# Stacking the heads of a graph attention kernel in pairs, with half of adj_t loaded behind them

### Which function is being tuned?

```python
# 512 targets, 512 neighbours, D = 128, 8 heads of 16; adj is 0/1, about 3% ones
msg = h_neigh[None, :, :] + E[adj]
q = (x @ Wq.T + bq).reshape(512, 8, 16)
k = (msg @ Wk.T + bk).reshape(512, 512, 8, 16)
v = (msg @ Wv.T + bv).reshape(512, 512, 8, 16)
scores = einsum('bhd,bnhd->bhn', q, k) / sqrt(16)
scores = where(adj[:, None, :] == 0, -1e9, scores)
attn = where(adj[:, None, :] == 0, 0, softmax(scores, axis=-1))
out = einsum('bhn,bnhd->bhd', attn, v).reshape(512, 128)
return layernorm(x + out @ Wo.T + bo)
```

### What was edited?

The four heads of a group become two pairs: 24 stacking transfers of 64 KB instead of 12 of 128 KB. SyncE issues blocks 0, 1, 3 of the first two pairs and all six blocks of the last two; GpSimd issues blocks 2 and 5, ScalarE block 4, of the first two. `adj_cols` is loaded by chunks: 0 and 2 ahead of the stacks, 1 and 3 behind the second pair's. Value chunks 0 and 1 are projected right behind the keys. Two matmuls on idle data stand ahead of row tile 6. ScalarE takes the first key part before the second query part, and a bias tile of each of ScalarE and VectorE stands later.

```diff
@@ -33,6 +33,12 @@
 N_GROUPS = N_HEADS // GROUP
 LANE = PARTS // GROUP
 
+PAIR = 2
+N_PAIRS = N_HEADS // PAIR
+
+FIRST_PAIRS = 2
+BY_SP = ((0, 1, 3), (0, 1, 3), (0, 1, 2, 3, 4, 5), (0, 1, 2, 3, 4, 5))
+
 BLOCK_PARTS = ((0, 0), (0, 1), (1, 0), (1, 1), (0, 2), (2, 0))
 SCORE_ROWS = len(BLOCK_PARTS) * D_HEAD
 SHIFTED_ROWS = SCORE_ROWS + 2
@@ -45,6 +51,7 @@
 
 
 WARM_START = 6
+WARM_STACKS = 2
 MASK_BIAS = -float(2 ** 30)
 NEG_MAX_CEILING = float(2 ** 29)
 SCORE_SCALE = float(D_HEAD) ** -0.5
@@ -65,8 +72,8 @@
 COPY_AFTER = 28
 TURN_FIRST_AT = 4
 
-VALUES_AFTER = (12, 14, 16)
-VALUES_COPY_AFTER = 10
+VALUES_AFTER = (13, 17)
+VALUES_COPY_AFTER = 12
 MAX_ROWS_AFTER = 1
 ROW_BANKS = 3
 COL_BANKS = 3
@@ -170,7 +177,7 @@
         k_loaded = sem("k_loaded")
         v_loaded = sem("v_loaded")
         adj_rows_loaded = [sem(f"adj_rows_loaded_{t}") for t in range(TILES)]
-        adj_cols_loaded = sem("adj_cols_loaded")
+        adj_cols_loaded = [sem(f"adj_cols_loaded_{c}") for c in range(CHUNKS)]
         eye_loaded = sem("eye_loaded")
         bv_loaded = sem("bv_loaded")
         resid_loaded = sem("resid_loaded")
@@ -189,8 +196,9 @@
         mask_bias_ready = sem("mask_bias_ready")
         bias_cols_by_act = sem("bias_cols_by_act")
         idle_ready = sem("idle_ready")
-        stacked = [sem(f"stacked_{g}") for g in range(N_GROUPS)]
-        stacked_by_pool = [sem(f"stacked_by_pool_{g}") for g in range(N_GROUPS)]
+        stacked_by_sp = [sem(f"stacked_by_sp_{pair}") for pair in range(N_PAIRS)]
+        stacked_by_pool = [sem(f"stacked_by_pool_{pair}") for pair in range(FIRST_PAIRS)]
+        stacked_by_act = [sem(f"stacked_by_act_{pair}") for pair in range(FIRST_PAIRS)]
         ones_ready = sem("ones_ready")
         ones_row_ready = sem("ones_row_ready")
         value_ones_ready = sem("value_ones_ready")
@@ -226,13 +234,13 @@
         edges_kept_by_dve = sem("edges_kept_by_dve")
         stored = sem("stored")
 
-        def stack(eng, g, b, done):
+        def stack(eng, pair, b, done):
 
 
             q_slot, k_slot = BLOCK_PARTS[b][0], 3 + BLOCK_PARTS[b][1]
 
-            eng.dma_start(stacks[b:SCORE_ROWS:len(BLOCK_PARTS), GROUP * g:GROUP * (g + 1), :, :],
-                          parts[g:PARTS:N_GROUPS, q_slot:k_slot + 1:k_slot - q_slot, :]).then_inc(done, 16)
+            eng.dma_start(stacks[b:SCORE_ROWS:len(BLOCK_PARTS), PAIR * pair:PAIR * (pair + 1), :, :],
+                          parts[pair:PARTS:N_PAIRS, q_slot:k_slot + 1:k_slot - q_slot, :]).then_inc(done, 16)
 
         block = ctx.enter_context(nc.Block())
@@ -243,21 +251,26 @@
             sp.dma_start(bv_row[:], bv).then_inc(bv_loaded, 16)
             for t in range(TILES):
                 sp.dma_start(adj_rows[:, t, :], adj[t * PARTS:(t + 1) * PARTS, :]).then_inc(adj_rows_loaded[t], 16)
-            sp.dma_start(adj_cols[:], adj_t.rearrange("(c p) t -> p c t", p=PARTS)).then_inc(adj_cols_loaded, 16)
-
-            for g in range(N_GROUPS):
-                if g == 0:
-                    sp.wait_ge(q_parts_ready, 1)
-                    sp.wait_ge(k_parts_ready, 1)
-                stack(sp, g, 0, stacked[g])
-                if g == 0:
-                    sp.wait_ge(k_parts_ready, 2)
-                    sp.wait_ge(q_parts_ready, 2)
-                stack(sp, g, 1, stacked[g])
-                stack(sp, g, 3, stacked[g])
-                if g == 0:
-                    sp.wait_ge(k_parts_ready, 3)
-                stack(sp, g, 4, stacked[g])
+            def load_cols(c):
+                sp.dma_start(adj_cols[:, c, :], adj_t[c * PARTS:(c + 1) * PARTS, :]).then_inc(adj_cols_loaded[c], 16)
+
+            load_cols(0)
+            load_cols(2)
+            for pair in range(N_PAIRS):
+                for b in BY_SP[pair]:
+                    if pair == 0 and b == 0:
+                        sp.wait_ge(q_parts_ready, 1)
+                        sp.wait_ge(k_parts_ready, 1)
+                    if pair == 0 and b == 1:
+                        sp.wait_ge(k_parts_ready, 2)
+                        sp.wait_ge(q_parts_ready, 2)
+                    if pair == 1 and b == 0:
+                        sp.wait_ge(k_parts_ready, 3)
+                        sp.wait_ge(q_parts_ready, 3)
+                    stack(sp, pair, b, stacked_by_sp[pair])
+                if pair == 1:
+                    load_cols(1)
+                    load_cols(3)
             sp.dma_start(x_rows[:], x.rearrange("(t p) d -> p t d", p=PARTS)).then_inc(resid_loaded, 16)
             sp.dma_start(bo_all[:], bo.to_broadcast([PARTS, D])).then_inc(resid_loaded, 16)
             for half in range(2):
@@ -281,18 +294,19 @@
             pool.wait_ge(q_whole_ready, 1)
             nc.gpsimd.tensor_scalar(q_first[:, 1, :], q_whole[:], of_head[1], None,
                                     ALU.mult).then_inc(q_first_by_pool, 1)
-            for g in range(N_GROUPS):
-                if g == 0:
+            for pair in range(FIRST_PAIRS):
+                if pair == 0:
                     pool.wait_ge(q_parts_ready, 2)
                     pool.wait_ge(k_parts_ready, 1)
-                stack(pool, g, 2, stacked_by_pool[g])
-                if g == 0:
+                stack(pool, pair, 2, stacked_by_pool[pair])
+                if pair == 0:
                     pool.wait_ge(q_parts_ready, 3)
-                stack(pool, g, 5, stacked_by_pool[g])
-
-            pool.wait_ge(adj_cols_loaded, 16)
+                stack(pool, pair, 5, stacked_by_pool[pair])
+
             for n, s in enumerate(POOL_TILES):
                 h, c = divmod(s, CHUNKS)
+                if h == 0:
+                    pool.wait_ge(adj_cols_loaded[c], 16)
                 words = probs[:, h, c, :].bitcast(i32)
                 pool.wait_ge(exps_done, s + 1)
                 if n:
@@ -309,7 +323,7 @@
             def keep_warm(ps, n):
 
                 for _ in range(n):
-                    nc.tensor.matmul(ps[:], idle[:, 0:PARTS], idle[:], start=True, stop=True)
+                    nc.tensor.matmul(ps, idle[:, 0:PARTS], idle[:], start=True, stop=True)
 
             def cut(ps, part, ready, n, done):
@@ -317,11 +331,16 @@
                 nc.tensor.matmul(ps, minus_identity[:], part, start=False, stop=True,
                                  skip_group_check=True).then_inc(done, 1)
 
+            def whole_pair(pair):
+                pe.wait_ge(stacked_by_sp[pair], 16 * len(BY_SP[pair]))
+                if pair < FIRST_PAIRS:
+                    pe.wait_ge(stacked_by_pool[pair], 16 * 2)
+                    pe.wait_ge(stacked_by_act[pair], 16)
+
             def row_tile(i):
                 h, t = divmod(i, TILES)
-                if i in (FIRST_TILES, GROUP * TILES):
-                    pe.wait_ge(stacked[h // GROUP], 16 * 4)
-                    pe.wait_ge(stacked_by_pool[h // GROUP], 16 * 2)
+                if i == FIRST_TILES or h >= PAIR and i % (PAIR * TILES) == 0:
+                    whole_pair(h // PAIR)
                 if i >= ROW_BANKS:
                     pe.wait_ge(rows_maxed, i - ROW_BANKS + 1)
                 cols = slice(t * PARTS, (t + 1) * PARTS)
@@ -362,8 +381,7 @@
                     pe.wait_ge(max_rows_ready, h + 1)
                 if s == 0:
                     pe.wait_ge(ones_ready, 1)
-                    pe.wait_ge(stacked[0], 16 * 4)
-                    pe.wait_ge(stacked_by_pool[0], 16 * 2)
+                    whole_pair(0)
                     pe.wait_ge(q_parts_ready, 3)
                     pe.wait_ge(k_parts_ready, 3)
                 if s == CHUNKS:
@@ -431,14 +449,15 @@
 
             q_ps, k_ps = col_ps[:, 2, :], col_ps[:, 1, :]
             pe.wait_ge(idle_ready, 1)
-            keep_warm(misc_ps, WARM_START)
+            keep_warm(misc_ps[:], WARM_START)
             pe.wait_ge(q_loaded, 16)
             nc.tensor.matmul(q_ps, wq_t, x_t, start=True, stop=True).then_inc(q_projected, 1)
             pe.wait_ge(msg_ready, 1)
             nc.tensor.matmul(k_ps, wk_t, msg_t[:], start=True, stop=True).then_inc(k_projected, 1)
+            project_values(0)
+            project_values(1)
             pe.wait_ge(identity_ready, 1)
             cut(q_ps, parts[:, 0, :], q_parts_ready, 1, q_cut)
-            project_values(0)
             pe.wait_ge(q_first_by_dve, 1)
             pe.wait_ge(k_whole_ready, 1)
             row_tile(0)
@@ -449,6 +468,8 @@
 
             n_tiles = N_HEADS * TILES
             for i in range(2, LEAD - 1):
+                if i == FIRST_TILES:
+                    keep_warm(col_ps[:, 0, :], WARM_STACKS)
                 row_tile(i)
                 if i == TURN_FIRST_AT:
                     turn_max(0)
@@ -466,7 +487,7 @@
                 if s + LEAD - 1 < n_tiles:
                     row_tile(s + LEAD - 1)
                     if s + LEAD - 1 in VALUES_AFTER:
-                        project_values(1 + VALUES_AFTER.index(s + LEAD - 1))
+                        project_values(2 + VALUES_AFTER.index(s + LEAD - 1))
```

(31 more changed lines are left out.)

### Where does the old version spend its time?

How to read it: one execution, slowest core, us unless ns; L and a number is a source line. 1 busy time by engine, 2 the same in 40 slices (tenths; PEclk the granted TensorE clock), 3 DMA queues, 4 the chain that set the end, 5 groups by cost and what they waited for, 6 DMA issues and landing times.

```text
span 57.5 us, 876 instructions
## 1 busy us (share of the span) xinstructions
PE 46.9 (81%) x268; PEld 20.0 (35%) x268; DVE 39.8 (69%) x111; ACT 32.9 (57%) x60; POOL 31.1 (54%) x32
## 2 busy tenths in 40 slices
PE   1999879998719499999988999989999699989000
PEld 0342155441103145635223232332213467468000
DVE  2003896869328999956897893897999994166640
ACT  4300264965406745198598989858498990523600
POOL 2998392291001898967818888894957950000000
PEclk9999999999999999999999999999999999999999
DMA  0789999977999500000000000000000000000033
GB/s 0 184 335 237 339 325 404 338 198 234 261 214 194 111 0 0 0 6 0 0 0 0 11 0 0 0 0 0 6 0 0 0 0 11 0 0 0 0 89 93
DMA packets 4038, 5.17 MB, mean 90 GB/s; under 512 B 401, under 2 KB 2578, under 8 KB 4034
## 3 DMA queue, kind: packets, MB, share of 16 engines
q1 hardware_dynamic: 3762, 4.40, 27.2%
q0 software_dynamic: 272, 0.72, 4.6%
HBM read 3.28 MB, written 0.26 MB: 62 GB/s over the span
## 4 chain that ended last, share of the span: by engine, by line
PE 53%; ACT 16%; DVE 12%; DMA 9%; issue 4%; DVEq 1%; ACTq 0%
PE col_ps L377 9%; DMA stacks<-parts 9%; PE row_ps L334 7%; PE mix_ps L402 7%; PE row_ps L402 6%; PE misc_ps L312 5%; ACT probs L537 5%; PE misc_ps L355 4%; ACT stacks L530 4%; PE col_ps L436 3%; ACT parts L504 3%; PE col_ps L380 3%; DVE neg_max L620 3%; PE mix_ps L344 3%; DVE masked L632 2%
## 5 line engine op out<-in xcount | busy, mean ns | idle before, releaser
L300 POOL TENSOR_TENSOR probs<-probs,adj_cols 128x512 int32<-128x512 int32 x16 | 20.8, 1298 | 11.3 <-ACT probs L537 10.0
L632 DVE CUSTOM_DVE_ANT_0 masked<-row_ps,bias_rows 128x512 bf16<-128x512 f32 x32 | 21.2, 687 | 6.7 <-PE row_ps L334 6.6
L537 ACT ACTIVATE probs<-col_ps 128x512 f32<-128x512 f32 x32 | 17.3, 603 | 5.0 <-PE col_ps L377 4.0
L377 PE MATMUL col_ps<-stacks 98*128 98x512 bf16 x32 | 12.0, 384 | 0.8 <-ACT probs L537 0.3
L334 PE MATMUL row_ps<-stacks 96*128 96x512 bf16 x26 | 9.8, 382 | 1.6 <-DMA stacks<-parts 1.6
L530 ACT CAST stacks<-misc_ps 2x512 bf16<-2x512 f32 x8 | 4.6, 577 | 4.8 <-PE misc_ps L355 4.8
L377 PEld LDWEIGHTS col_ps<-stacks 98*128 98x128 bf16 x32 | 3.1, 97 | 8.5 <-ACT probs L537 3.2
L334 PE MATMUL row_ps<-k_whole,q_first 128*128 128x512 f32 x12 | 6.0, 610 | 0.0
L647 DVE SCALAR_TENSOR_TENSOR probs<-probs,adj_cols 128x512 f32<-128x512 f32 x4 | 4.6, 1219 | 0.0
L334 PEld LDWEIGHTS row_ps<-stacks 96*128 96x128 bf16 x26 | 2.5, 98 | 5.9 <-DMA stacks<-parts 2.4
L380 PE MATMUL col_ps<-bias_cols,identity_b 128*128 128x512 bf16 x12 | 4.6, 380 | 0.0
(11 more groups left out here) (80 smaller groups left out, 56.5 us busy)
## 6 DMA issues: line engine op xcount, KB each, us to landing
adj_rows<-adj SPq DMA_DIRECT2D x4, 256.0 KB, 5.7
adj_cols<-adj_t SPq DMA_DIRECT2D x1, 1024.0 KB, 8.6
stacks<-parts SPq DMA_DIRECT2D x8, 128.0 KB, 4.5
stacks<-parts POOLq DMA_DIRECT2D x4, 128.0 KB, 3.6
q_in<-q_pack SPq DMA_DIRECT2D x1, 321.5 KB, 3.0
k_in<-k_pack SPq DMA_DIRECT2D x1, 321.5 KB, 3.6
x_rows<-x SPq DMA_DIRECT2D x1, 256.0 KB, 4.0
out<-normed SPq DMA_DIRECT2D x2, 128.0 KB, 1.8
```

What stands on the lines that cost most here:

```text
L300: nc.gpsimd.tensor_tensor(words, words, adj_cols[:, c, :], ALU.mult).then_inc(edges_kept_by_pool, 1)
L377: last = nc.tensor.matmul(ps, keys[0:SHIFTED_ROWS, h, c * PARTS:(c + 1) * PARTS], queries[0:SHIFTED_ROWS, h, :], start=True, stop=masked_l ...
L537: nc.scalar.activation(probs[:, h, c, :], col_ps[:, s % COL_BANKS, :], ACT.Exp, scale=SCORE_SCALE).then_inc(exps_done, 1)
L632: nc.vector.tensor_tensor_reduce(out=masked[:, i % MASKED_SLOTS, :], in0=row_ps[:, i % ROW_BANKS, :], in1=bias_rows[:, t, :], scale=-1.0, ...
```

### How fast was the old version?

| | |
|---|---|
| median of three runs | 60.62 us |
| the profiled execution's own time | 59.73 us |
| its span in the trace | 57.5 us |
| TensorE busy | 46.9 us, 81% |
| VectorE busy | 39.8 us, 69% |
| ScalarE busy | 32.9 us, 57% |
| GpSimd busy | 31.1 us, 54% |
| chain that ended last: TensorE, ScalarE, VectorE, DMA | 53%, 16%, 12%, 9% |
| granted TensorE clock, mean of the span | 0.999 |

### Did it help?

The edit saved 3.8% of the run time.

The changed kernel took 57.82 us (median of five, 57.47 to 62.45) against 60.62 us before (59.64 to 65.96): ratio 0.962, 95% interval 0.954 to 0.970, or 2.3 us of 60.6.

A forecast was written before the change was run, and what follows sets the result against it. The prediction took a transfer, the stacking transfer ahead of row tile 6, to bound the kernel where the change acts. It summed 1.2 + 0.3 = 1.5 us off 60.62, giving 59.1 us, range 57.9 to 60.5.

The forecast's parts named there:

- The wait and its removal: Ahead of row tile 6: TensorE's 1.6 us wait for the stacking transfer goes, less two idle matmuls; about 1.2 us.
- the first pair's last transfer: Stacking block issued near 11.95 us, by ScalarE: takes about 3 us, landing at 15.0, before row tile 5 ends.
- Why the transfers became short: Stacking transfers ahead of row tile 6: 512 KB instead of 1 MB of adj_t ahead, six blocks of 64 KB, not 128.
- The values: Behind 20 us: one of four value projections leaves the dense stretch, 0.63 us on the chain, half counted, 0.3 us.
- The second value projection fits into TensorE's idle time: Before the cuts behind row tiles 0 and 1: the added early projection fits TensorE's idle time; no cost counted.
- The late candidates: SyncE's pair 2 transfers land near 21 to 22 us, wanted near 22.5; ScalarE's issues and moved bias fit idle time.
- The feared loss of 1 us: Strongest counter-case: SyncE's eighteen issues and adj_t chunks make pairs 1 and 2 land 1 us late each, giving 60.7 us.

The follow-up runs named there:

- second trace: The changed kernel run once more with nothing altered, for a trace at a TensorE clock near 1.0; 58.3 us, ratio 0.967 [0.944, 0.989].

### Why was the prediction right in direction and short in size?

**What gave the time.** The main cause is the size of the transfers that must land before row tile 6, the first that reads the stacked heads. Before, TensorE waited 1.6 us there for a 128 KB transfer that took 5.0 us. With 64 KB for a pair of heads the transfers took 2.3 us in the median and TensorE did not wait. With the pairs alone undone and all else as changed, the wait came back (1.28 us, behind a transfer of 4.97 us) and the kernel took 59.6 us, ratio 0.979 [0.969, 0.990], against 0.962 [0.954, 0.970] for the whole change.

The traces divide the gain. All numbers are us; the end of row tile 5 and the start of row tile 6 are counted from the start of the span. The matmuls overlap, so a row tile can start before the one ahead of it has ended.

| kernel | tile 5 ends | tile 6 starts | span | left from tile 5's end | left from tile 6's start |
|---|---|---|---|---|---|
| before | 15.43 | 17.01 | 57.5 | 42.1 | 40.5 |
| before, with the values' part alone | 20.28 | 20.12 | 59.7 | 39.4 | 39.6 |
| changed, second trace | 16.67 | 16.95 | 56.5 | 39.8 | 39.6 |
| changed, with the values' part undone | 15.69 | 15.95 | 56.4 | 40.7 | 40.5 |
| changed, with all of adj_t ahead | 15.68 | 15.94 | 55.5 | 39.8 | 39.6 |
| changed, with groups of four heads | 15.58 | 17.29 | 57.0 | 41.4 | 39.7 |
| changed, with the values' weights loaded earlier | 15.77 | 16.04 | 55.6 | 39.8 | 39.6 |

The transfers act ahead of row tile 6's start: they change the last column by 0.1 us at most. The values' part acts behind it: 40.5 us without it, 39.6 or 39.7 with it, whatever the transfers are.

**The wait and its removal: right.** The prediction said that row tile 6's wait would go, less two idle matmuls, for 1.2 us. From the end of row tile 5, 42.1 us were left before and 40.7 with the values' part of the change undone. So the transfers' part is 1.4 us. VectorE's maximum of row tile 6 followed that of row tile 5 by 1.98 us before and by 0.65 after, which is the 1.3 us that the prediction read for VectorE. The forecast that the first pair's last transfer, still issued near 12 us, needs about 3 us was also met: in the trace with all of adj_t ahead, ScalarE's two took 2.9 us in the median.

**Why the transfers became short: half right.** The prediction named two reasons, half as much of adj_t ahead and half as many bytes to land. Only the second counted. With all four chunks of adj_t ahead of the stacks again, the kernel took 57.86 us, ratio 0.970 [0.954, 0.987], its span was 55.5 us and TensorE did not wait. Nor did the third issuing queue open the wait: it was in place in the kernel with groups of four, and ScalarE's own transfer was the one that took 4.97 us. The Trainium skill has the reason under "DMA: Bandwidth & Descriptors", "Issuing engines are not separate DMA queues": transfers from any engine share the same 16 DMA engines, and a further queue saves only issue time. The trace agrees with it in that the last transfer took 4.97 us from the third queue and 5.02 us before. Whether the pairs would do without the third queue was not run. The same page of the Trainium skill, under "Anatomy of one DMA — SWDGE (gpsimd) path", has about 2.0 us fixed for a GpSimd transfer plus bytes at 436 GB/s, by which a lone transfer of 128 KB would take 2.3 us, as an estimate; the shortest in the kernel with groups of four, over all issuing engines, took 2.3 us, and the median 4.2. That speaks for the bytes of all transfers together as what was waited for, and not those of one; no run changed one without the other.

**The values: the term that was mis-sized.** The prediction took one of the projections behind 20 us as leaving the dense stretch, 0.63 us, and counted half, 0.3 us, since VectorE had "little more room". It measured 0.9 us (40.5 against 39.6 us left from row tile 6's start, with pairs and, within 0.1 us, with groups of four as well). The runs count ScalarE's new order of its parts with it. The term was sized from one projection, but all three stood on the chain. The chain of waits with the values' part undone, then that of the changed kernel, from the stretch where they part:

```profile
20.55 0.22 PE mix_ps L361 x2
20.78 0.41 PE mix_ps L363 x2
...
22.39 0.22 PE mix_ps L361 x2
22.61 0.41 PE mix_ps L363 x2
...
24.83 0.22 PE mix_ps L361 x2
25.06 0.41 PE mix_ps L363 x2
```

```profile
22.50 0.51 issue
...
23.70 0.60 DVE masked L659
...
25.63 0.22 PE mix_ps L361 x2
25.86 0.41 PE mix_ps L363 x2
```

The first has three pairs of `mix_ps` rows, 3 x 0.63 us, as the kernel before has behind 20 us. The second has one, and VectorE's maxima hold the chain where the others stood. Two projections off the chain are worth 1.26 us at most, and VectorE takes back 0.4. The 0.9 us rests on the traces; the timed ratios of the two kernels (0.967 and 0.975) have intervals that overlap.

**"The second value projection fits into TensorE's idle time": wrong.** It was wrong in two ways. TensorE idled 0.65 us there before, up to its first cut; with the load in time (all of adj_t ahead) each projection took 0.84 us there, and the first cut came 1.07 us later. The cut before, then that trace:

```profile
7.59 0.38 PE L317 MATMUL col_ps<-parts,minus_identity 128*128 128x512 bf16 x1 [0.65 <-ACT parts L509]
```

```profile
6.99 0.49 PE L360 MATMUL mix_ps<-v_in,msg_t 128*128 128x128 f32 x2
...
7.83 0.49 PE L360 MATMUL mix_ps<-v_in,msg_t 128*128 128x128 f32 x2
...
8.66 0.39 PE L330 MATMUL col_ps<-parts,minus_identity 128*128 128x512 bf16 x1
```

One of the two projections only moved from behind that cut to ahead of it, so row tile 5 ended 0.25 us later than before. The other way was not counted at all: the projections also need the values' weights. Their load was issued at 1.96 us and took 5.1 us before, so it landed at 7.1, while TensorE was free at 6.95. In the traces with the projections early it took 4.9 to 6.6 us, and TensorE waited 0.5 us in one, 1.6 in two and 2.2 in one, and not at all in a fifth. What stood behind it came later: against the trace without a wait the first cut was 1.0 us later after one wait of 1.6 us, and 1.9 and 2.9 us later after the waits of 1.6 and 2.2 us behind which the clock fell too; after 0.5 us it was not later, since TensorE was free sooner there. Loading these weights earlier, on SyncE's queue, took the wait away and gave 57.13 us and a ratio of 0.944 [0.938, 0.951] in place of 57.82 us and 0.962. That is 0.7 us by the times and 1.1 by the ratios, but its trace leaves 39.8 us behind row tile 5, as the others with pairs and early values do; so where that gain over the executions without a long wait lies is not shown.

**The late candidates: right.** The eighteen issues on SyncE and the two chunks of adj_t among them delayed nothing: no trace with pairs has a wait of TensorE for a stacking transfer. ScalarE's two issues and its moved bias held nothing either: it still waited 0.6 us for TensorE ahead of its first exponentials. The feared loss of 1 us did not come.

**Sum.** 1.4 + 0.9 us in the stretch, less 0.25 us ahead of it where the load is in time, give 2.0 us (spans 57.5 and 55.5), against 1.5 forecast. The median of 57.82 us lies just below the forecast range of 57.9 to 60.5; the ratio of 0.962 on 60.62 us, 58.3, lies inside it. That the forecast came this near owes something to chance, as the values' gain was put too low and the cost of their new place at nothing.

### What carries over to other kernels?

When an engine waits for a set of transfers, cut the set to what its first consumer needs; here half the bytes opened the gate, and neither a third issuing queue nor a load moved behind did it alone. Before work is moved into an engine's idle time, add up what moves there against the idle time, and look up the landing of every operand it reads: an operand that landed 0.1 us too late on the page became a wait of up to 2.2 us. When something is taken out of a dense stretch, count every instance of it on the chain, and then what the next engine allows.

### What did the runs show of the hardware?

The load of `v_in`, issued on GpSimd's queue at 1.96 us, took 4.9 to 6.6 us over seven traces. The cost of waiting for it was not its length alone. Granted clock by stretch (columns: us, busy us and instructions of each engine, PEclk, DMA share, GB/s), in the first trace of the changed kernel:

```profile
6.50:8.60 2.10, 0.00 (x0) 0.00 (x0) 1.31 (x3) 1.24 (x2) 1.77 (x1) 0.97 0.99 374
8.60:16.00 7.40, 7.37 (x17) 3.94 (x18) 1.71 (x5) 1.95 (x3) 0.67 (x2) 0.55 0.17 58
```

in the second, after a wait of 1.6 us:

```profile
8.00:16.00 8.00, 7.75 (x27) 3.85 (x28) 5.05 (x15) 3.67 (x6) 2.38 (x5) 1.00 0.46 144
```

and in the kernel before with the values' part alone, after a wait of 1.6 us too:

```profile
8.30:16.00 7.70, 7.67 (x17) 4.00 (x18) 2.88 (x7) 2.31 (x5) 2.04 (x4) 0.56 0.54 184
```

TensorE idled 2.1 us at a clock of 0.97, and the clock was 0.55 in the 7.4 us after it, close to the lower of its two levels, 1.2 GHz. After 1.6 us idle it stayed at 1.00 in one trace and was 0.56 in the other. So nearly the same wait left the clock alone in one execution and halved it in another. The two traces of the changed kernel have spans of 60.3 and 56.5 us, and only 0.6 us of that is the longer wait. The Trainium skill ("TensorE: Matmul & The Clock Gate", "What's actually happening") tells of a gate that sets the clock by how busy the array has recently been, which the fall behind an idle stretch fits; why 1.6 us was enough in one execution and not in the other, no run here shows.

VectorE's `neg_max` instruction with two operands (128x4) took 0.17 us when GpSimd stood still and up to 1.0 us when GpSimd was at its masking, and then it ended 0.02 us behind GpSimd's instruction: 19.62 against 19.60 us in the second trace of the changed kernel, 22.80 against 22.78 in the kernel before with the values' part alone. So a matmul put ahead of the column tiles may cost time on VectorE, by way of ScalarE and GpSimd.
